# One DLRM tower with a three-layer CIN: layer 0's last 40 pairs as one stacked f32r product, its shifted rows copied in other pieces, and TensorE turning the identity at the start

## The chip, the cores and the metric

The kernel runs on one core of one Trainium2 chip. The metric is the device time of one execution in microseconds (us), lower is better. Engines: TensorE (PE, its weight loads PEld), VectorE (DVE), ScalarE (ACT), GpSimd (POOL) and SyncE (SP), which issues most transfers.

## What is computed

39 table rows of 16 numbers are looked up for each of 512 samples (e, 512 x 39 x 16). Three layers of outer products follow (CIN), each summed over the 16 numbers, and a small MLP:

```python
def _cin_layer(X0, Xi, W, b):
    H = W.shape[0]
    F0_, Fi = (X0.shape[1], Xi.shape[1])
    Wr = W.reshape(H, F0_, Fi)
    return jnp.einsum('hjk,bjd,bkd->bhd', Wr, X0, Xi) + b[None, :, None]
...
for W, b in Ws:
    Xi = _cin_layer(X0, Xi, W, b)
    res.append(Xi.sum(axis=2))
...
h = jnp.maximum(h @ W_top1 + b_top1, 0.0)
h = jnp.maximum(h @ W_top2 + b_top2, 0.0)
y = h @ W_top3
```

## The kernel before

**Tiling.** The 512 samples are 64 tiles of 8 samples (8 x 16 = 128 columns each), four tiles to a quad, 16 quads. For every quad the gathered rows are turned on TensorE into x0 (fields on the partitions, 512 columns). Layer 0 multiplies each pair of fields once: as W0 enters symmetrically there are 780 pairs, and the kernel lays them in seven chunks. Chunk c is the elementwise product of xa (x0's rows three times over, each copy rotated by seven more) with a window of x0 that begins c rows lower; six chunks have 117 rows and the last 78. Each chunk is one fp32 product on TensorE that adds into one PSUM bank, ps_x1 (`layer0`, L901).

**Who makes a chunk.** SP's queue copies the rows inside SBUF: three transfers make xa (`share_rows`, L305), six cut the windows (`cut_window`, L310). POOL multiplies them, one instruction for a chunk (`multiply`, L423); before its second chunk of a quad it waits until all windows of that quad have landed. For the first quad, DVE makes the products: of the first tile's 128 columns in PSUM after shift matmuls (L937, L942, L953), of the other 384 columns after transfers (`share_rest` L274, `cut_rest` L278, `multiply_rest` L773).

**Layers 1 and 2.** For each tile, layer 1 runs in ten groups of up to four fields; each group is three f32r products (high by high, high by low, low by high; L976 to L978) into one of five PSUM banks. ACT empties seven of the groups (L606) and DVE three (L795, L797), each scaled by x0; DVE sums them in an early and a late reduction (L804, L812), and from quad 2 on POOL adds some of them first (`add_groups`, L428), which the early reduction waits for. Layer 2 is folded into sums per sample (`sum_d`, L993) after group 6 of the next tile, and is finished at the end.

**The order of the work** is written out by hand. Each engine runs its own stream in order; tables say behind which group (tile of the quad, group) a step stands. Layer 0 of the next quad stands behind groups of this quad:

```python
MULTIPLIED_IN = {(0, 0): [2], (0, 1): [3], (1, 0): [4], (1, 1): [5], (2, 0): [6]}
MULTIPLIED_AHEAD = {(3, 1): [0, 1]}
REPEATED_IN = (1, 1)
TURNED_AFTER, KEPT_AFTER = (2, 4), (2, 6)
THIRD_TURNED_AFTER, THIRD_KEPT_AFTER = (3, 1), (3, 3)
SUMMED_AFTER = {(0, 2): 0, (0, 5): 1, (0, 8): 2, (1, 1): 3, (1, 8): 4, (2, 8): 5, (3, 2): 6}
```

In one round for quad q, SP waits for x0 of q, issues the three shares and six windows, then lays out the gathered rows of quad q+1 (`lay_out`, 16 small copies, L297), then moves some weights. POOL repeats the laid-out rows (`repeat_rows`, L411 and L413), and TensorE turns them (`turn_rows`, L870); for quad 3 this turn stands behind group 1 of quad 1's last tile.

Of the kernel before, what the change touches and what calls it, by code (L numbers as in the profile page):

```python
# [26 lines left out]
CHUNKS = -(-SHIFTS // SPC)  # L27
REP = SPC * F
XROWS = REP + CHUNKS - 1
# [47 lines left out]
SUMMED_AFTER = {(0, 2): 0, (0, 5): 1, (0, 8): 2, (1, 1): 3, (1, 8): 4, (2, 8): 5, (3, 2): 6}  # L77
THIRD_SUMMED_AFTER = {(0, 4): 0, (0, 7): 1, (0, 9): 2, (1, 2): 3, (1, 8): 4, (2, 8): 5, (3, 2): 6}
SECOND_SUMMED_AFTER = {(1, 9): 0, (2, 1): 1, (2, 3): 2, (2, 5): 3, (2, 7): 4, (3, 0): 5, (3, 2): 6}

# [32 lines left out]
SYM = F + CHUNKS - 1  # L113
# [16 lines left out]
def chunk_rows(c):  # L130
    return F * sum(c + CHUNKS * a < SHIFTS for a in range(SPC))


def build(nc, dense_ctx, ids, bases, table, W_top1, b_top1, W_top2, b_top2, W_top3, W0, b0, W1, b1, W2, b2, out):
# [8 lines left out]
    with ExitStack() as ctx:  # L143
# [42 lines left out]
        g_lo = [x[:, par, :] for par in range(2) for x in (x1_hi, x1_lo)]  # L186
        xt = sb("xt", [P, 2, QT, F])
# [16 lines left out]
        w0_sym = flat_prod[:, 0:CHUNKS * REP]  # L204
# [17 lines left out]
        pick = flat_g[:, sym_at + SYM * F:sym_at + SYM * F + REP]  # L222
# [15 lines left out]
        first_moved, first_z = sem("first_moved"), sem("first_z")  # L238
# [50 lines left out]
        def _(sp):  # L289
# [10 lines left out]
            def share_rows(q, landed):  # L300

                wait(sp, z_made, CHUNKS * q)
                for a in range(SPC):
                    at = -CHUNKS * a % F
                    sp.dma_start(xa[F * a:F * (a + 1), :], x0[at:at + F, q % 2, :]).then_inc(landed, 16)  # L305

            def cut_window(q, c, landed):
                wait(sp, z_used, CHUNKS * (q - 1) + c + 1)
                n = chunk_rows(c)
                sp.dma_start(bz[0:n, c, :], x0[c:c + n, q % 2, :]).then_inc(landed, 16)  # L310
# [11 lines left out]
            for a in range(SPC):  # L322
                share_rest(sp, a)
            for c in range(1, CHUNKS, 2):
                cut_rest(sp, c)

# [19 lines left out]
            for q in range(1, QUADS):  # L346
                sp.wait_ge(x0_made, q + 1)
                share_rows(q, shared[q % 2])
                for c in range(1, CHUNKS):
                    cut_window(q, c, cut[q % 2])  # L350
                if q + 1 < QUADS:
                    lay_out(q + 1)
                if 0 <= q - 2 < W2_PARTS:
# [29 lines left out]
        def _(pool):  # L383
# [31 lines left out]
            def multiply(q, c):  # L415
                if c == 0:
                    wait(pool, shared[q % 2], 16 * SPC * ((q + 1) // 2))
                    wait(pool, z_used, CHUNKS * (q - 1) + 1)
                if c == 1:
                    wait(pool, cut[q % 2], 16 * (CHUNKS - 1) * ((q + 1) // 2))  # L420
                r = chunk_rows(c)
                window = bz[0:r, c, :] if c else x0[0:r, q % 2, :]
                nc.gpsimd.tensor_tensor(bz[0:r, c, :], window, xa[0:r, :], ALU.mult).then_inc(z_made, 1)  # L423
# [94 lines left out]
        def _(act):  # L518
# [25 lines left out]
            def keep_turn(n):  # L544
# [6 lines left out]
                elif what == "w0":  # L551
                    c = 4 * g
                    full = [x for x in range(c, min(c + 4, CHUNKS)) if chunk_rows(x) == REP]
                    if c + 4 >= CHUNKS:
                        r = chunk_rows(CHUNKS - 1)
                        nc.scalar.copy(w0t[0:r, CHUNKS - 1, :], bank[0:r, len(full) * H:(len(full) + 1) * H])
                    dst = w0t[0:REP, c:c + len(full), :]
                    src = bank[0:REP, 0:len(full) * H].rearrange("p (c h) -> p c h", h=H)
# [22 lines left out]
            nc.scalar.copy(xa[0:REP, 0:P], ps_g[0:REP, 0:P]).then_inc(first_xa, 1)  # L581
            nc.scalar.copy(rest, turned[:, :, 1:, :]).then_inc(x0_made, 1)
            act.wait_ge(x0_made, 1)
            for c in range(2, CHUNKS, 2):
# [9 lines left out]
            def keep_rest_x1():  # L594
                act.wait_ge(z_used, CHUNKS)
                nc.scalar.activation(x1_hi[:, 0, P:], ps_x1[:, P:], ACT.Identity,
                                     bias=b0_col[:, 0:1]).then_inc(x1_hi_made, 1)

# [18 lines left out]
            for T in range(TILES):  # L617
# [47 lines left out]
        def _(dve):  # L665
# [8 lines left out]
            for a in range(SPC):  # L674
                at = -CHUNKS * a % F
                ins = nc.vector.tensor_copy(pick[:, F * a:F * (a + 1)], ident[:, at:at + F])
            ins.then_inc(pick_made, 1)
# [414 lines left out]
```

## Time and profile before

| | |
|---|---|
| median of 3 runs | 684.32 us (683.29 to 684.53) |
| the profiled execution | 682.85 us |
| its span, and what lies around it | 681.0 us, 1.85 us |
| granted TensorE clock over the span | 0.997 |
| busy, share of the span: PE, ACT, DVE, POOL | 97%, 83%, 75%, 65% |

An engine's busy time tells how much it had to do, not who sets the end. That is read from the chain of waits and from the idle time ahead of an instruction with its releaser in brackets. Times in the rows are us from the span's start; the state of TensorE's clock stands as a share of 2.4 GHz.

### The profile page before, as it was taken

To read this page: it belongs to the slowest core of one execution; us is meant where nothing else is said; L and a number is where in the kernel's file an instruction comes from. 1 tells how busy PE (TensorE), PEld (TensorE's weight loads), DVE (VectorE), ACT (ScalarE), POOL (GpSimd) and SP (SyncE) were. 2 spreads that over 40 slices of the span, in tenths; PEclk is the share of its full clock that TensorE was granted. 3 is DMA by queue.
4 is the path that set the end of the run, shared out by engine and by line. 5 is a ranking of instruction groups with operands and counts; after the bars stand their busy time and mean duration, and the time that the engine had idled before them with its cause. 6 is when DMAs were issued, how large, how long until landed. Compare 5 with 4: busy or idle time off the path is not lost.

```text
span 681.0 us, 10371 instructions
## 1 busy us (share of the span) xinstructions
PE 658.8 (97%) x2686; PEld 487.0 (72%) x2686; DVE 513.1 (75%) x984; ACT 568.1 (83%) x1997; POOL 444.6 (65%) x437
## 2 busy tenths in 40 slices
PE   4799989999999999999999999999999999999998
PEld 3666766677777777777777777777777777777683
DVE  5587977687787778777777877777877777888780
ACT  3686968798898989898988888898989898999672
POOL 6667473887778877787777788787877646333000
PEclk9899999999999999999999999999999999999999
DMA  7231143231423333333312213031313131004300
GB/s 212 77 98 8 29 97 106 40 97 8 145 50 106 89 95 98 69 98 68 97 9 59 45 24 79 7 98 6 98 6 98 5 109 67 1 1 145 155 1 0
DMA packets 107532, 46.02 MB, mean 68 GB/s; under 512 B 80897, under 2 KB 92941, under 8 KB 107474
## 3 DMA queue, kind: packets, MB, share of 16 engines
q1 hardware_dynamic: 101427, 42.82, 23.9%
q0 software_dynamic: 5120, 1.29, 2.4%
q10 hardware_dynamic: 927, 1.26, 0.7%
q8 instruction: 21, 0.34, 0.2%
q14 instruction: 37, 0.30, 0.1%
HBM read 13.81 MB, written 5.24 MB: 28 GB/s over the span
## 4 chain that ended last, share of the span: by engine, by line
PE 79%; ACT 1%; issue 0%; DVE 0%; POOL 0%; DVEq 0%; ACTq 0%
PE ps_y L976 18%; PE ps_y L978 18%; PE ps_y L977 18%; PE ps_x L901 11%; PE ps_g L993 4%; PE ps_tr L870 1%; PE ps_y L1039 1%; PE ps_y L1038 1%; PE ps_y L1037 1%; ACT prod L606 1%; PE ps_y L1051 1%; PE ps_y L987 1%; PE ps_tr L878 1%; PE ps_tr L891 1%; PE ps_tr L987 0%
## 5 line engine op out<-in xcount | busy, mean ns | idle before, releaser
L606 ACT ACTIVATE prod<-ps_y,xt 128x128 f32<-128x128 f32 x1792 | 495.0, 433 | 74.2 <-PE ps_y L978 64.9
L976 PE MATMUL ps_y<-w_hi,x_hi 128*128 128x512 f32 (+1 forms) x640 | 312.3, 488 | 4.4 <-DVE prod L797 2.7
L978 PE MATMUL ps_y<-w_hi,x_lo 128*128 128x512 f32 (+1 forms) x640 | 249.0, 389 | 0.0
L977 PE MATMUL ps_y<-w_lo,x_hi 128*128 128x512 f32 (+1 forms) x640 | 248.9, 389 | 0.0
L428 POOL TENSOR_TENSOR prod<-prod 128x512 f32<-128x512 f32 x112 | 144.7, 1292 | 100.4 <-ACT prod L606 98.6
L797 DVE SCALAR_TENSOR_TENSOR prod<-ps_y,xt,prod 128x128 f32<-128x128 f32 x576 | 165.0, 344 | 49.7 <-PE ps_y L978 49.5
L399 POOL DMA_INDIRECT rows<-in_table,index x160 | 154.1, 963 | 53.2 <-issue 27.1
L804 DVE TENSOR_REDUCE prod<-prod 128x128 f32<-128x1536 f32 (+1 forms) x64 | 120.6, 1884 | 63.7 <-ACT prod L606 63.7
L976 PEld LDWEIGHTS ps_y<-w_hi,x_hi 128*128 128x128 f32 x640 | 120.5, 188 | 57.6 <-issue 23.2
L977 PEld LDWEIGHTS ps_y<-w_lo,x_hi 128*128 128x128 f32 x640 | 120.7, 189 | 48.5 <-issue 25.0
L423 POOL TENSOR_TENSOR room<-room 117x512 f32<-117x512 f32 (+1 forms) x105 | 135.4, 1293 | 19.2 <-DMA room<-room 19.1
L978 PEld LDWEIGHTS ps_y<-w_hi,x_lo 128*128 128x128 f32 x640 | 120.4, 188 | 25.8
L812 DVE TENSOR_REDUCE x<-prod 128x128 f32<-128x1536 f32 x64 | 112.0, 1750 | 13.3 <-ACT prod L606 10.8
L901 PE MATMUL ps_x<-room,w0t 117*128 117x512 f32 (+1 forms) x210 | 108.2, 595 | 2.7 <-POOL room L423 2.5
L901 PEld LDWEIGHTS ps_x<-room,w0t 117*128 117x128 f32 (+1 forms) x210 | 38.4, 189 | 11.1 <-POOL room L423 3.4
L993 PE MATMUL ps_g<-bd,x 128*128 128x320 f32 x128 | 44.8, 431 | 0.0
L795 DVE TENSOR_SCALAR prod<-ps_y,xt 128x128 f32<-128x128 f32 x128 | 38.6, 344 | 1.1 <-PE ps_y L978 1.0
L615 ACT COPY g_all<-ps_g 128x320 f32<-128x320 f32 x64 | 31.4, 491 | 3.3 <-PE ps_g L993 3.3
L993 PEld LDWEIGHTS ps_g<-bd,x 128*128 128x128 f32 x128 | 24.0, 188 | 6.1 <-DVE x L812 0.5
L650 ACT CAST g_hi<-g_all 128x512 fp32r<-128x512 f32 x39 | 23.9, 621 | 4.5 <-PE ps_y L1039 2.3
L715 DVE TENSOR_TENSOR bd<-ps_tr,mask 128x1248 f32<-128x1248 f32 x16 | 23.2, 1448 | 0.0
L870 PEld LDWEIGHTS ps_tr<-ident,emb_room 128*123 128x123 f32 x64 | 15.7, 312 | 3.9 <-DVE emb_room L751 2.9
(118 smaller groups left out, 319.8 us busy)
## 6 DMA issues: line engine op xcount, KB each, us to landing
room<-room SPq DMA_DIRECT2D x75, 234.0 KB
room<-room SPq DMA_DIRECT2D x45, 78.0 KB
emb_room<-rows SPq DMA_DIRECT2D x168, 5.0 KB
rows<-in_table,index POOLq DMA_INDIRECT x160
w_hi_dram<-g_all SPq DMA_DIRECT2D x5, 512.0 KB, 5.0
w_lo_dram<-g_all SPq DMA_DIRECT2D x5, 512.0 KB, 6.0
room<-room SPq DMA_DIRECT2D x15, 156.0 KB
g_all<-in_L_rec_W SPq DMA_DIRECT2D x9, 256.0 KB, 6.4
```

Of the source, the lines that this page charges most:

```text
L399: pool.indirect_dma_start(out=rows[0:n, q % 2, g, :], out_offset=None, in_=table, in_offset=bass.IndirectOffsetOnAxis(ap=index[0:n, q % 2, ...
L423: nc.gpsimd.tensor_tensor(bz[0:r, c, :], window, xa[0:r, :], ALU.mult).then_inc(z_made, 1)
L428: nc.gpsimd.tensor_tensor(prod[:, SLOT[a]:SLOT[a] + 2], prod[:, SLOT[a]:SLOT[a] + 2], prod[:, SLOT[b]:SLOT[b] + 2], ALU.add).then_inc(pool ...
L606: ins = nc.scalar.activation(prod[:, SLOT[k] + m // 2, :, m % 2], ps_y[:, g % YBANKS, m * H:(m + 1) * H], ACT.Copy, scale=xt[:, q % 2, ti, ...
L797: ins = nc.vector.scalar_tensor_tensor(out=a, in0=y, scalar=x, in1=a, op0=ALU.mult, op1=ALU.add)
L804: nc.vector.tensor_reduce(prod[:, BIASED, :, 0], prod[:, EARLY if T >= FREE_QUADS * QT else EARLY_FIRST].rearrange("p n h l -> p h n l"), ...
L812: nc.vector.tensor_reduce(x2[:, T % 2, :], prod[:, LATE[T % 2]].rearrange("p n h l -> p h n l"), AX_XY, ALU.add).then_inc(reduced, 1)
L901: nc.tensor.matmul(ps_x1[:], w0t[0:r, c, :], bz[0:r, c, :], start=c == 0, stop=c == CHUNKS - 1).then_inc(z_used, 1)
L976: nc.tensor.matmul(y, hi, w1_hi[:, cols], start=True, stop=False)
L977: nc.tensor.matmul(y, hi, w1_lo[:, cols], start=False, stop=False)
L978: nc.tensor.matmul(y, lo, w1_hi[:, cols], start=False, stop=True).then_inc(y_made, 1)
L993: nc.tensor.matmul(ps_g[:, 0:(F + 1) * TB], x2[:, T % 2, :], bd[:, T // QT % 2, T % QT].rearrange("p j b -> p (j b)"), start=True, stop=Tr ...
```

## The change

**Chunks.** x0 and xa get all 128 rows. xa's fourth part (rows 117 to 127) is x0 from field 21 on. Chunks 0 to 3 now have 128, 127, 126 and 125 rows, chunks 4 and 5 have 117, and the 40 pairs that are left are a seventh chunk, LAST, made of four runs of ten rows on either side. A window of over 117 rows is cut in two transfers (0 to 117, and the rest). So SP issues for a quad 4 shares, 8 windows and 8 runs, where it issued 3 and 6.

**Stacking, from quad 4 on.** ACT rounds LAST's products to f32r (`split_last`, behind group 4 of the quad's second tile), DVE takes the rest of them (behind that tile's last group), SP copies both so that 120 rows stand under each other (high, high, low), and TensorE multiplies them in one f32r product by weights that stand as high, low, high. Quads 0 to 3 multiply LAST's 40 rows in fp32.

**The start.** DVE makes two more small selection matrices; TensorE makes seven shifts and one pick where it made six and one; and it turns the identity 16 times, eight times when the weights are turned and eight times after the first gather has landed.

```diff
+STEP = 6
+CHUNKS = STEP + 1
+LAST = STEP
+EXTRA, EXTRA_CHUNKS = 21, 4
+RUN = 10
+RUNS = [(11, 29), (11, 30), (11, 31), (11, 32)]
+LEFT_ROWS = RUN * len(RUNS)
...
-MULTIPLIED_IN = {(0, 0): [2], (0, 1): [3], (1, 0): [4], (1, 1): [5], (2, 0): [6]}
+MULTIPLIED_IN = {(0, 0): [LAST], (0, 1): [2], (1, 0): [3], (1, 1): [4], (2, 0): [5]}
+FOURTH_MULTIPLIED_IN = {(0, 0): [2], (0, 1): [3], (1, 0): [LAST], (1, 1): [4], (2, 0): [5]}
...
-SUMMED_AFTER = {(0, 2): 0, (0, 5): 1, (0, 8): 2, (1, 1): 3, (1, 8): 4, (2, 8): 5, (3, 2): 6}
+SUMMED_AFTER = {(0, 2): 0, (0, 8): 1, (1, 1): 2, (1, 8): 3, (2, 5): 4, (2, 8): LAST, (3, 2): 5}
+FOURTH_SUMMED_AFTER = {(0, 4): 0, (0, 7): 1, (0, 9): 2, (1, 2): 3, (1, 8): LAST, (2, 8): 4, (3, 2): 5}
...
+STACKED_FROM = 4
+SPLIT_LAST_AFTER = (1, 4)
...
+def window_parts(c):
+    n = chunk_rows(c)
+    return [(0, REP)] + ([(REP, n)] if n > REP else [])
...
+def share_parts():
+    return [(F * a, F * (a + 1), -STEP * a % F) for a in range(SPC)] + [(REP, P, EXTRA)]
...
+            def load_runs(q, landed):
+                if q - 1 >= STACKED_FROM:
+                    sp.wait_ge(z_lo_made, q - STACKED_FROM)
+                else:
+                    sp.wait_ge(z_used, CHUNKS * (q - 1) + summed(q - 1).index(LAST) + 1)
+                for n, (l, r) in enumerate(RUNS):
+                    at = slice(RUN * n, RUN * (n + 1))
+                    sp.dma_start(left[at, :], x0[l:l + RUN, q % 2, :]).then_inc(landed, 16)
+                    sp.dma_start(bz[at, LAST, :], x0[r:r + RUN, q % 2, :]).then_inc(landed, 16)
+
+            def stack(q):
+                sp.wait_ge(z_lo_made, q - STACKED_FROM + 1)
+                sp.dma_start(z_stack[LEFT_ROWS:2 * LEFT_ROWS, :].bitcast(F32),
+                             z_stack[0:LEFT_ROWS, :].bitcast(F32)).then_inc(z_stacked, 16)
+                sp.dma_start(z_stack[2 * LEFT_ROWS:, :].bitcast(F32), z_low.bitcast(F32)).then_inc(z_stacked, 16)
...
                 share_rows(q, shared[q % 2])
-                for c in range(1, CHUNKS):
+                for c in range(1, LAST):
                     cut_window(q, c, cut[q % 2])
+                load_runs(q, runs_ld[q % 2])
                 if q + 1 < QUADS:
                     lay_out(q + 1)
...
+                if q >= STACKED_FROM:
+                    stack(q)
...
+                if c == LAST:
+                    wait(pool, runs_ld[q % 2], 16 * 2 * len(RUNS) * ((q + 1) // 2))
...
+                    if STACKED_FROM <= q + 1 < QUADS and (ti, g) == SPLIT_LAST_AFTER:
+                        split_last(q + 1)
...
+            nc.vector.tensor_copy(chunk_cols[:, 0:STEP, REP:P], sym_rows(EXTRA, STEP, P - REP))
+            for n, (l, r) in enumerate(RUNS):
+                v, u = max(l, r % F), min(l, r % F)
+                ins = nc.vector.tensor_copy(chunk_cols[:, LAST, RUN * n:RUN * (n + 1)], sym_rows(F * v + u, 1, RUN)[:, 0, :])
...
+                if ti == SPLIT_LAST_AFTER[0] and STACKED_FROM <= q + 1 < QUADS:
+                    n = q + 1 - STACKED_FROM
+                    dve.wait_ge(z_hi_made, n + 1)
+                    wait(dve, z_stacked, 32 * n)
+                    nc.vector.tensor_tensor(z_low, bz[0:LEFT_ROWS, LAST, :], z_stack[0:LEFT_ROWS, :].bitcast(F32),
+                                            ALU.subtract).then_inc(z_lo_made, 1)
...
+                if c == LAST and q >= STACKED_FROM:
+                    pe.wait_ge(w0_stacked, 32)
+                    pe.wait_ge(z_stacked, 32 * (q - STACKED_FROM + 1))
+                    w, z = w0_stack[:], z_stack
...
+            def stay_awake():
+                for _ in range(8):
+                    nc.tensor.transpose(ps_tr[:, 0:P], ident[:], ident[:])
+
+            stay_awake()
+            pe.wait_ge(gathered[0], 16 * GATHERS)
+            stay_awake()
+            pe.wait_ge(regrouped_dve, 1)
             turn_rows(0)
```

## Rows read from the trace of the kernel before

**Rows 1.** The page, busy time by engine over the whole span.

```profile
PE 658.8 (97%) x2686; PEld 487.0 (72%) x2686; DVE 513.1 (75%) x984; ACT 568.1 (83%) x1997; POOL 444.6 (65%) x437
```

**Rows 2.** Windows: stretch, length, busy us and instructions, granted clock, DMA share, GB/s.

```profile
130.00:560.00 430.00, 430.00 (x1778) 324.35 (x1778) 334.16 (x652) 382.42 (x1391) 333.36 (x317) 1.00 0.28 66
```

**Rows 3.** Timeline of PE around two layer 0 products of one quad.

```profile
305.52 1.02 PE L901 MATMUL ps_x<-room,w0t 117*128 117x512 f32 x2
...
306.62 0.39 PE L977 MATMUL ps_y<-w_lo,x_hi 128*128 128x512 f32 x1
306.86 0.39 PE L978 MATMUL ps_y<-w_hi,x_lo 128*128 128x512 f32 x1
...
314.73 1.02 PE L901 MATMUL ps_x<-room,w0t 117*128 117x512 f32 x2
```

**Rows 4.** Timeline of ACT and DVE in the same quad.

```profile
319.91 1.15 ACT L606 ACTIVATE prod<-ps_y,xt 128x128 f32<-128x128 f32 x4 [0.46 <-PE ps_y L978]
...
305.28 0.68 DVE L847 TENSOR_TENSOR g_all<-ps_tr,g_all 128x512 fp32r<-128x512 f32 x1
```

**Rows 5.** Timeline of SP's queue: start, time of all issues of the group, line, count.

```profile
330.55 2.50 SPq L305 DMA_DIRECT2D room<-room  x3
...
345.94 10.59 SPq L297 DMA_DIRECT2D emb_room<-rows  x16
367.33 2.49 SPq L305 DMA_DIRECT2D room<-room  x3
```

**Rows 6.** Line L377, late weight loads: issue time in ns, least, median, most.

```profile
L377 SPq DMA_DIRECT2D w_hi<-w_hi_dram x5: 319/320/343, 621.4 to 627.5; - x5
```

**Rows 7.** Timeline of DVE in the first 36 us.

```profile
2.11 0.35 DVE L676 COPY g_all<-ident 128x39 f32<-128x39 f32 x3
...
19.39 0.32 DVE L749 COPY emb_room<-emb_room 128x312 f32<-128x312 f32 x1 [0.18 <-ACT emb_room L284]
...
34.89 1.12 DVE L773 TENSOR_TENSOR room<-room 117x384 f32<-117x384 f32 x2
```

**Rows 8.** Timeline of SP's queue in the first three quads.

```profile
22.62 2.58 SPq L274 DMA_DIRECT2D room<-room  x3
25.24 2.52 SPq L278 DMA_DIRECT2D room<-room  x3
...
56.85 11.51 SPq L297 DMA_DIRECT2D emb_room<-rows  x16
...
82.98 4.80 SPq L310 DMA_DIRECT2D room<-room  x6
87.88 11.38 SPq L297 DMA_DIRECT2D emb_room<-rows  x16
```

**Rows 9.** Timeline of PE: turn of quad 0, tile 1's start, two steps of quad 1.

```profile
19.85 1.16 PE L870 MATMUL ps_tr<-ident,emb_room 128*123 128x128 f32 x4 [2.66 <-DVE emb_room L751]
...
40.69 0.51 PE L976 MATMUL ps_y<-w_hi,x_hi 128*128 128x512 f32 x1 [0.79 <-DVE x_lo L778]
...
92.91 1.12 PE L901 MATMUL ps_x<-room,w0t 117*128 117x512 f32 x2 [0.29 <-POOL room L423]
...
104.64 0.94 PE L870 MATMUL ps_tr<-ident,emb_room 128*123 128x128 f32 x4
```

**Rows 10.** Timeline of POOL in quads 1, 2 and a later one.

```profile
69.69 0.44 POOL L411 COPY emb_room<-emb_room 128x312 f32<-128x312 f32 x1 [3.99 <-DMA emb_room<-rows]
...
91.56 7.51 POOL L423 TENSOR_TENSOR room<-room 117x512 f32<-117x512 f32 x6 [1.58 <-DMA room<-room]
...
101.67 0.45 POOL L411 COPY emb_room<-emb_room 128x312 f32<-128x312 f32 x1
...
120.57 1.29 POOL L423 TENSOR_TENSOR room<-room 117x512 f32<-117x512 f32 x1 [4.44 <-DMA room<-room]
...
307.62 1.30 POOL L428 TENSOR_TENSOR prod<-prod 128x512 f32<-128x512 f32 x1 [1.12 <-ACT prod L606]
```

**Rows 11.** Window ahead of the first tile, same columns as rows 2.

```profile
21.00:27.00 6.00, 5.35 (x33) 5.13 (x32) 2.25 (x7) 1.84 (x6) 4.56 (x5) 0.72 0.38 93
```

More of the change, by code:

```diff
@@ L130, in chunk_rows @@
 def chunk_rows(c):
-    return F * sum(c + CHUNKS * a < SHIFTS for a in range(SPC))
+    return LEFT_ROWS if c == LAST else P - c if c < EXTRA_CHUNKS else REP
+def window_parts(c):
+    n = chunk_rows(c)
+    return [(0, REP)] + ([(REP, n)] if n > REP else [])
+WINDOWS = sum(len(window_parts(c)) for c in range(1, LAST))
+def share_parts():
+    return [(F * a, F * (a + 1), -STEP * a % F) for a in range(SPC)] + [(REP, P, EXTRA)]
 def build(nc, dense_ctx, ids, bases, table, W_top1, b_top1, W_top2, b_top2, W_top3, W0, b0, W1, b1, W2, b2, out):
@@ L321, in _ @@
             sp.wait_ge(x0_made, 1)
-            for a in range(SPC):
-                share_rest(sp, a)
-            for c in range(1, CHUNKS, 2):
+            for part in share_parts():
+                share_rest(sp, part)
+            for c in range(1, LAST, 2):
                 cut_rest(sp, c)
+            for n, (l, r) in enumerate(RUNS):
+                at = slice(RUN * n, RUN * (n + 1))
+                sp.dma_start(left[at, P:], x0[l:l + RUN, 0, P:]).then_inc(first_runs, 16)
+                sp.dma_start(bz[at, LAST, P:], x0[r:r + RUN, 0, P:]).then_inc(first_runs, 16)
             def load_w2(n):
@@ L498, in between @@
                 if q + 1 < QUADS:
-                    for c in MULTIPLIED_IN.get((ti, part), ()):
+                    for c in (MULTIPLIED_IN if q + 1 >= STACKED_FROM else FOURTH_MULTIPLIED_IN).get((ti, part), ()):
                         multiply(q + 1, c)
@@ L552, in keep_turn @@
                     c = 4 * g
-                    full = [x for x in range(c, min(c + 4, CHUNKS)) if chunk_rows(x) == REP]
+                    full = range(c, min(c + 4, LAST))
                     if c + 4 >= CHUNKS:
[L555 to L558, printed above, removed]
+                        r = chunk_rows(LAST)
+                        nc.scalar.copy(w0t[0:r, LAST, :], bank[0:r, len(full) * H:(len(full) + 1) * H])
+                    dst = w0t[:, c:c + len(full), :]
+                    src = bank[:, 0:len(full) * H].rearrange("p (c h) -> p c h", h=H)
                 else:
@@ L580, in _ @@
             act.wait_ge(first_xa_moved, 1)
-            nc.scalar.copy(xa[0:REP, 0:P], ps_g[0:REP, 0:P]).then_inc(first_xa, 1)
+            nc.scalar.copy(xa[:, 0:P], ps_g[:, 0:P]).then_inc(first_xa, 1)
             nc.scalar.copy(rest, turned[:, :, 1:, :]).then_inc(x0_made, 1)
             act.wait_ge(x0_made, 1)
-            for c in range(2, CHUNKS, 2):
+            for c in range(2, LAST, 2):
                 cut_rest(act, c)
```

161 lines of the change are left out of this document (103 added, 58 removed).

## The prediction

> **What bounds the kernel now.** I read the page's busy shares first, then the windows, the timeline of TensorE with what ended its idle time, and last the timelines of SP's queue, POOL and DVE. TensorE is busy for 658.8 of 681.0 us [rows 1]. That alone shows no bound, but from 130 to 560 us it is busy for all 430.00 us at full clock, while ACT is busy for 382 of them and the others for less [rows 2]. So from quad 3 on an instruction taken from TensorE's stream is time gained, as long as nobody then comes late for it. In the first 130 us the reader is to see the opposite: TensorE's waits in quads 0 to 2 end with a DMA or with POOL and DVE, which had waited for one [rows 9, 10]. There SP's queue sets the pace, and SP's queue is where the change puts most of its new instructions.
>
> **The gain.** A layer 0 product of 512 columns is two fp32 passes. It starts at 305.52; the second product behind it, at 306.62, comes 1.10 us later, where f32r products follow each other by 0.24 (306.62 to 306.86) [rows 3]. So it costs 1.10 - 0.24 = 0.86 us, and stacked as one f32r product 0.24. That saves 0.62 us in each of quads 4 to 15: 12 x 0.62 = 7.4 us. The fp32 products of quads 0 to 3 keep their number and columns; more rows cost no columns.
>
> **What hides the stacking.** ACT's copy costs about what its other full-width work does and stands where ACT next waits 0.46 us for TensorE [rows 4], so about 0.1 us of lateness is left, five PSUM banks deep. If that cover went, ACT would empty group 6 late. DVE's subtraction is priced by the same operation at L847, 0.68 us [rows 4]. Behind it stand the spread of the next quad and the tile's late reduction, on which `sum_d` in group 6 of the next tile waits, most of a tile later. SP's two stacking copies come after the next quad's layout and are needed almost a tile later; only the weight transfers queue behind them. I take all this as nothing.
>
> **The price of a small transfer** decides the rest, and no row has it. SP issues the 16 layout copies of 5 KB in 10.59 us, 0.66 each; the 78 KB shares take 2.50/3 = 0.83, the windows 4.80/6 = 0.80 [rows 5, 8]. A plain weight load takes 0.32 [rows 6], about 0.36 with the gap to the next. A run is 20 KB inside SBUF and lies nearer to the 5 KB copy, so I take 0.66, with 0.36 and 0.83 as the ends. The Trainium skill (DMA: Bandwidth & Descriptors, Rules for kernel authors) says that small transfers should be coalesced, as under 64 KB one pays mostly overhead. By that rule the eight runs have the wrong shape, and the time would come out nearer to the first rival below. The layout copies do overlap their landings, so in these rows it is the issue that repeats.
>
> **What the start loses** (at 0.66):
> - *First rows.* DVE makes about five more small copies for W0, at 0.35/3 = 0.12 [rows 7]: 0.6 us ahead of regrouping quad 0. DVE then waited 0.18 us for ACT anyway, so 0.4 us reach the chain. The selection matrices are made while DVE waits for weights: nothing.
> - *Tile 1.* After x0, SP issues six large transfers (22.62 to 27.76, 5.14 us [rows 8]) and eleven small ones, 7.26 us: from 22.62 + 0.4 it ends at 35.4. A layout landed 1.33 us behind its last issue (68.36 to 69.69 [rows 8, 10]), so the last chunk's rows stand at 36.7 and its product, 0.56 us, ends at 37.3. Before, that chain ended at 36.0 [rows 7]. The spread, the early reduction and x1_lo follow on DVE, and TensorE waited for x1_lo at 40.69 [rows 9]. Loss 1.3 us (0.4 to 3.3).
> - *Quad 1, second chunk of the next quad.* POOL waited 1.58 us for the windows and TensorE 0.29 for POOL [rows 9, 10]. The windows' last issue comes 4 x 0.66 - 0.80 = 1.8 us later, but the large ones drain while the small ones are issued. Between 0 and 1.8 I take 0.9.
> - *Quad 3's rows.* The layout followed the windows at once (87.88) and ended at 99.26 [rows 8]. It now stands behind 12 more transfers and one less: 12 x 0.66 - 0.80 = 7.1 us. It ends at 106.4, lands at 107.7, and POOL's repeat (0.45 us [rows 10]) ends at 108.1. TensorE wants these rows at 104.64 + 0.9 = 105.5 [rows 9]. Loss 2.6 us (0.1 to 4).
> - *Quad 3's second chunk.* POOL already waited 4.44 us for windows here [rows 10], with little of it reaching TensorE: 0.5 (0 to 0.9).
> - *The turned identity.* The clock averages 0.72 between 21 and 27 us [rows 11]: of its two levels, 56% of 6 us at 1.2 GHz, which lost 0.56 x 6 x 0.5 = 1.7 us. Ahead of it TensorE had idled for 2.66 us [rows 9]. The turns fill most of that gap, so they bring 0 to 1.7 us on the first tile. I count 0, since the end of tile 0 now hangs on the last chunk's rows and not on TensorE. The Trainium skill (TensorE: Matmul & The Clock Gate, Part 4) says that transposes do not count as busy for the clock in the same way; by it the clock falls all the same. The sum is equal by both.
>
> Loss 1.3 + 0.9 + 2.6 + 0.5 = 5.3 us; gain 7.4. Left: 2.1 us. The profiled execution took 682.85 us, 681.0 of span and 1.85 around it; the median of the runs is 684.32, 1.5 above it. Taken from the median: **682.2 us**.
>
> **What must hold in every later quad.** The shares start at 330.55 [rows 5]. At 0.66 they last 2.50 + 0.66, the windows 5 x 0.80 + 3 x 0.66 = 6.0, the runs 5.3: the runs land at 330.55 + 14.5 + 1.33 = 346.3. POOL now makes LAST first, then an addition, then chunk 2, three steps of 1.3 [rows 10]: 350.2. TensorE wants chunk 2 behind (1, 1). Before, chunk 3 stood there, at 314.73 [rows 3], a period of 36.78 later (330.55 to 367.33) at 351.5, less the gain 350.9. So 0.7 us are to spare.
>
> **Rivals.**
> - *The runs come late (slower).* Each 0.1 us on a small issue moves chunk 2 by 1.2 us, so beyond 0.66 + 0.7/12 = 0.72 us TensorE waits in front of (1, 1) in twelve quads. At 0.75 it is 0.4 x 12 = 5 us, and the start loses 2.3 more: 684.3 + 5.3 + 2.3 + 5 - 7.4 = 689.5. At the share's 0.83 it is 1.3 x 12 = 16, the start loses 10 in all: 703. For it: runs and shares are copies of the same rows. Against: they are a quarter of the size. Chance 0.36. The Trainium skill's rule on small transfers (DMA: Bandwidth & Descriptors) points the same way.
> - *Short issues (faster).* At 0.36 only the 0.4 of DVE and 0.1 of the layout are left of the losses: 684.3 - 7.4 + 0.5 = 677.4. For it: plain two-dimensional transfers went out in 0.32. Against: those came from DRAM, and no group of copies inside SBUF went out faster than 0.66 each [rows 5]. Chance 0.26.
> - *The f32r product saves nothing*, as a hidden weight load or a wait at the stacked rows takes the 0.62 us back in every quad: 684.3 + 5.3 = 689.6. Against it stand 1778 products and turns without a gap [rows 2]. Chance 0.04.
>
> **How the numbers follow.** The forecast has 0.34; its own range is 679.5 to 685, from the bounds of its four losses. A measurement of this kernel can tell about 0.2%, 1.4 us, from no change. Of the forecast two thirds lie below 682.9, with the short issues 0.23 + 0.26: faster 0.48. A quarter of it and little of the rivals lie within 1.4 us: 0.12. Slower has the rest, 0.40. The range goes from 676, the gain without losses and some of the clock's, to 695, a price of 0.78 in the first rival. Above it some 0.13 are left, below 0.05.
>
> **What would show it.** Right: LAST's product in quads 4 to 15 as one 120-row f32r instruction, next product 0.24 us behind; SP's queue with 0.66 for a run; tile 1 of quad 0 starting near 42; a wait of TensorE of some 2.6 us for quad 3's rows near 106, ended by POOL's repeat; none from 140 to 560. Wrong: idle TensorE in front of (1, 1) with POOL's product as its releaser, POOL waiting for a DMA ahead of LAST; or a run's issue far from 0.66. If tile 1 starts before 40.7, the last chunk's rows were not what held it, and the clock's share counts.

## The result and the profile after

The changed kernel takes 706.76 us (703.88 to 708.86), the kernel before 684.53 beside it: a ratio of 1.0316 (95% interval 1.0294 to 1.0338). That is slower, where 682.2 was forecast. The profiled execution took 702.13 us with a span of 699.9, and the sums over waits below are made within it. The eleven executions of the changed kernel took 702.13 to 708.86 us with granted clocks of 0.995 down to 0.983 over the span, and the profiled one is the shortest, so these sums stand 4.6 us below the median. Lines of the changed kernel: `layer0` L1032, layer 1 L1118 to L1120, `turn_rows` L995, POOL's products L507 and additions L512, shares L357, windows L380, runs L367 and L368, layout L350.

The page, busy time by engine:

```profile
PE 655.9 (94%) x2692; PEld 480.1 (69%) x2692; DVE 519.2 (74%) x1015; ACT 571.3 (82%) x2010; POOL 444.3 (63%) x437
```

The windows (columns as in [rows 2]):

```profile
130.00:560.00 430.00, 413.07 (x1718) 308.10 (x1719) 327.04 (x639) 374.18 (x1361) 333.82 (x317) 1.00 0.30 69
```

The waits of TensorE: who waited for what, us in total, times, longest.

```profile
PE ps_x L1032 <- POOL room L507: 24.1, 16, 3.3
```

Against [rows 1] TensorE is busy 2.9 us less, but between 130 and 560 us, where it never stood still [rows 2], 17 us are now idle. Sixteen waits for POOL's products hold 24.1 us. Where they lie, the timeline of TensorE shows:

```profile
42.87 0.50 PE L1118 MATMUL ps_y<-w_hi,x_hi 128*128 128x512 f32 x1 [1.22 <-DVE x_lo L892]
54.87 1.12 PE L1032 MATMUL ps_x<-room,w0t 127*128 127x512 f32 x2 [1.08 <-POOL room L507]
99.34 1.12 PE L1032 MATMUL ps_x<-room,w0t 127*128 127x512 f32 x2 [3.32 <-POOL room L507]
112.68 0.72 PE L995 MATMUL ps_tr<-ident,emb_room 128*128 128x128 f32 x4
131.48 1.12 PE L1032 MATMUL ps_x<-room,w0t 127*128 127x512 f32 x2 [1.56 <-POOL room L507]
...
338.46 0.63 PE L995 MATMUL ps_tr<-ident,emb_room 128*128 128x128 f32 x4
338.85 0.48 PE L1118 MATMUL ps_y<-w_hi,x_hi 128*128 128x512 f32 x1
...
342.95 0.40 PE L1032 MATMUL ps_x<-g_hi,w_stack 120*128 120x512 f32 x1
343.19 0.40 PE L1118 MATMUL ps_y<-w_hi,x_hi 128*128 128x512 f32 x1
...
362.35 0.40 PE L1120 MATMUL ps_y<-w_hi,x_lo 128*128 128x512 f32 x1
364.62 1.12 PE L1032 MATMUL ps_x<-room,w0t 126*128 126x512 f32 x2 [1.88 <-POOL room L507]
365.18 0.80 PE L1118 MATMUL ps_y<-w_hi,x_hi 128*128 128x512 f32 x1
365.82 0.40 PE L1119 MATMUL ps_y<-w_lo,x_hi 128*128 128x512 f32 x1
```

The stacked product works as meant: the next product comes 0.24 us behind it. But chunk 2 (126 rows), whose place is behind group 1 of the quad's second tile (the wait "in front of (1, 1)" of the forecast), waits 1.88 us, and so it does in eleven quads from quad 5 on, 0.7 to 2.4 us each. Such a wait costs more than the idle time in its bracket: 362.35 to 365.82 is 3.47 us, where product, two passes and product follow each other in 0.24 + 1.10 [rows 3]; so 2.13 us are lost for a bracket of 1.88.

What is late is read on SP's queue and POOL ahead of 364.62. SP's queue:

```profile
343.10 3.53 SPq L357 DMA_DIRECT2D room<-room  x4
346.67 6.30 SPq L380 DMA_DIRECT2D room<-room  x8
353.02 0.73 SPq L367 DMA_DIRECT2D g_hi<-room  x1
353.79 0.73 SPq L368 DMA_DIRECT2D room<-room  x1
...
358.37 0.72 SPq L368 DMA_DIRECT2D room<-room  x1
359.38 10.57 SPq L350 DMA_DIRECT2D emb_room<-rows  x16
```

POOL in the same quad:

```profile
355.73 1.30 POOL L507 TENSOR_TENSOR room<-room 127x512 f32<-127x512 f32 x1 [3.09 <-DMA room<-room]
...
358.13 1.30 POOL L512 TENSOR_TENSOR prod<-prod 128x512 f32<-128x512 f32 x1
360.53 1.29 POOL L507 TENSOR_TENSOR room<-room,g_hi 40x512 f32<-40x512 f32 x1 [1.10 <-ACT prod L697]
...
362.06 1.28 POOL L512 TENSOR_TENSOR prod<-prod 128x512 f32<-128x512 f32 x1
363.30 1.27 POOL L507 TENSOR_TENSOR room<-room 126x512 f32<-126x512 f32 x1
```

A run keeps the queue for 0.72 us and the next follows 0.04 later: 0.76, not 0.66. The last is out at 359.1; 1.4 us later LAST's product starts. The profile names ACT as its releaser. But what ACT had released was the addition ahead of it, which ended at 359.43 (358.13 + 1.30), and LAST's product waits for its runs alone: it is the DMA. Addition and chunk 2 follow with gaps under 0.3 us, and TensorE starts 0.05 us behind them.

**Where the 19 us of span come from.** The `sum_d` of quad 3's first tile starts at 169.64 before and 178.77 after, that of the last tile at 631.55 and 650.42. So 9.1 us are lost up to quad 3, where the four losses of the forecast gave 5.3, and 9.7 behind it, where it had a gain. Those 9.7 are the eleven waits, 16.4 us, with 0.25 more around each, less 7.4 for the stacked products and less 11 x 0.31 for the turns (below), together 8.3; the other 1.4 are not found in these rows. The stretch between these two `sum_d`, 461.9 us before and 471.6 after, leaves the start out, and the experiments are compared by it too.

### The profile page after: what moved, and what is told of

The parts are those of the page before. It is cut to its first block, busy times and chain, and to the rows that moved or that the text cites. A ratio compares the mean times of both kernels' runs of the same rounds, so it can differ in the third digit from the quotient of the medians.

```text
span 699.9 us, 10664 instructions
## 1 busy us (share of the span) xinstructions
PE 655.9 (94%) x2692; PEld 480.1 (69%) x2692; DVE 519.2 (74%) x1015; ACT 571.3 (82%) x2010; POOL 444.3 (63%) x437
## 4 chain that ended last, share of the span: by engine, by line
PE 55%; POOL 14%; SPq 13%; DMA 7%; issue 5%; ACT 4%; DVE 1%; POOLq 0%; ACTq 0%; DVEq 0%
PE ps_y L1118 12%; PE ps_y L1120 11%; PE ps_y L1119 11%; PE ps_x L1032 9%; SPq L380 8%; POOL room L507 7%; DMA room<-room 6%; POOL prod L512 4%; ACT prod L697 3%; PE ps_g L1135 3%; POOL rows L481 2%; SPq L357 2%; PE ps_y L1181 1%; PE ps_y L1180 1%; PE ps_y L1179 1%
## 5 line engine op out<-in xcount | busy, mean ns | idle before, releaser
L1118 PE MATMUL ps_y<-w_hi,x_hi 128*128 128x512 f32 (+1 forms) x640 | 307.3, 480 | 5.3 <-DVE prod L911 3.0
L1120 PE MATMUL ps_y<-w_hi,x_lo 128*128 128x512 f32 (+1 forms) x640 | 249.4, 390 | 0.0
L512 POOL TENSOR_TENSOR prod<-prod 128x512 f32<-128x512 f32 x112 | 144.8, 1293 | 68.3 <-ACT prod L697 66.9
L1118 PEld LDWEIGHTS ps_y<-w_hi,x_hi 128*128 128x128 f32 x640 | 120.7, 189 | 58.0 <-issue 19.7
L507 POOL TENSOR_TENSOR room<-room 128x512 f32<-128x512 f32 (+2 forms) x90 | 115.7, 1288 | 48.7 <-DMA room<-room 48.6
L1120 PEld LDWEIGHTS ps_y<-w_hi,x_lo 128*128 128x128 f32 x640 | 120.6, 188 | 26.1
L1032 PE MATMUL ps_x<-room,w0t 117*128 117x512 f32 (+5 forms) x186 | 98.1, 608 | 24.3 <-POOL room L507 24.1
L1032 PEld LDWEIGHTS ps_x<-room,w0t 117*128 117x128 f32 (+5 forms) x186 | 33.2, 191 | 37.7 <-POOL room L507 30.2
L507 POOL TENSOR_TENSOR room<-room,g_hi 40x512 f32<-40x512 f32 x15 | 19.2, 1281 | 15.6 <-DMA room<-room 13.4
```

Of the source, the lines that this page charges most:

```text
L507: nc.gpsimd.tensor_tensor(bz[0:r, c, :], window, left if c == LAST else xa[0:r, :], ALU.mult).then_inc(z_made, 1)
L512: nc.gpsimd.tensor_tensor(prod[:, SLOT[a]:SLOT[a] + 2], prod[:, SLOT[a]:SLOT[a] + 2], prod[:, SLOT[b]:SLOT[b] + 2], ALU.add).then_inc(pool ...
L1032: nc.tensor.matmul(ps_x1[:], w, z, start=c == 0, stop=c == summed(q)[-1]).then_inc(z_used, 1)
L1118: nc.tensor.matmul(y, hi, w1_hi[:, cols], start=True, stop=False)
L1120: nc.tensor.matmul(y, lo, w1_hi[:, cols], start=False, stop=True).then_inc(y_made, 1)
```

## The experiments

**LAST later.** POOL makes LAST at (1, 0), behind chunks 2 and 3, instead of at (0, 0) ahead of them, as quad 3 has it:

```diff
-MULTIPLIED_IN = {(0, 0): [LAST], (0, 1): [2], (1, 0): [3], (1, 1): [4], (2, 0): [5]}
+MULTIPLIED_IN = {(0, 0): [2], (0, 1): [3], (1, 0): [LAST], (1, 1): [4], (2, 0): [5]}
```

> Theory A (chunk 2 stands behind LAST on POOL, and LAST behind the eight runs on SP's queue): with LAST made two steps later by POOL, behind chunks 2 and 3, TensorE's waits in front of (1, 1) go, 18.0 us in twelve quads, and the time falls from 706.8 to about 689 (687 to 692). Theory B (the eight windows are late, so chunk 1 and all behind it): the waits stay, 704 or more. Theory C (the stacking chain of ACT, DVE and SP has no room): the waits move to the stacked product behind (2, 8), 700 or more.

Measured: 691.48 us, ratio 1.0101 (1.0066 to 1.0135), and one wait of 1.6 us for POOL is left from 130 to 560 us, in quad 3, instead of 16.8 us. So the chain through LAST's rows holds chunk 2. Five waits for DVE's products came up instead, 2.4 us together. POOL's and DVE's timelines ahead of one of them:

```profile
315.15 1.30 POOL L507 TENSOR_TENSOR room<-room 127x512 f32<-127x512 f32 x1 [3.44 <-DMA room<-room]
...
320.34 1.29 POOL L512 TENSOR_TENSOR prod<-prod 128x512 f32<-128x512 f32 x1
...
321.72 1.75 DVE L918 TENSOR_REDUCE prod<-prod 128x128 f32<-128x1536 f32 x1 [3.78 <-issue]
```

DVE's early reduction starts 0.09 us behind the end of POOL's second addition, and it does so ahead of all five. That addition stands behind chunks 1 and 2, and chunk 1 had waited 2.8 to 3.4 us for its windows. So the windows are the next bound. With all repairs below, a semaphore for each window among them, these waits were gone.

**Two more copies** of ten rows ahead of the runs:

```diff
+                for n in range(2):
+                    sp.dma_start(spare[RUN * n:RUN * (n + 1), :], x0[11:11 + RUN, q % 2, :]).then_inc(landed, 16)
                 for n, (l, r) in enumerate(RUNS):
...
```

> Two more copies of ten rows to a spare place ahead of the runs, 0.765 us each on SP's queue. Theory A: LAST and chunk 2 come 1.5 us later in each of twelve quads, 706.8 + 18 = 725, all of it as TensorE's wait in front of (1, 1). Theory B: the runs are not what POOL waits for longest, so under 3 us more, 707 to 710.

Measured: 738.88 us, ratio 1.0797 (1.0758 to 1.0836): more than either theory. TensorE's waits for POOL grew from 24.1 to 41.3 us, and another loss joined them. TensorE's timeline of one quad:

```profile
381.66 2.08 PE L1036 MATMUL ps_x<-room,w0t 126*128 126x512 f32 x2 [3.86 <-POOL room L511]
382.74 1.42 PE L1122 MATMUL ps_y<-w_hi,x_hi 128*128 128x512 f32 x1
383.96 0.63 PE L1123 MATMUL ps_y<-w_lo,x_hi 128*128 128x512 f32 x1
```

and the windows around it:

```profile
381.00:387.00 6.00, 5.34 (x11) 3.49 (x11) 4.88 (x9) 2.80 (x11) 5.01 (x5) 0.50 0.26 11
```

TensorE stood still for 3.86 us, and then its clock was at 1.2 GHz. The product behind the wait took 1.30 to 2.08 us instead of 1.12 in nine of the twelve quads from quad 4 on, and the mean clock is 0.97 from 130 to 560 us, where the changed kernel has 1.00. Between the two `sum_d` this execution takes 31.0 us more than the changed kernel's: the twelve waits are 17.5 of them, and the other 13.5 go with the lower clock. Ahead of that stretch it loses 5.9 us, of which 3.4 are a wait for quad 3's rows at 114.33.

**Fewer runs.** From quad 5 on the four left sides are not copied:

```diff
-                    sp.dma_start(left[at, :], x0[l:l + RUN, q % 2, :]).then_inc(landed, 16)
+                    if q <= STACKED_FROM:
+                        sp.dma_start(left[at, :], x0[l:l + RUN, q % 2, :]).then_inc(landed, 16)
...
```

> The changed kernel with four of the eight runs left out from quad 5 on (the left sides are not copied again, so LAST's products of these quads are of old rows); POOL's and TensorE's work stays as it is. Theory A (it is the issues on SP's queue ahead of chunk 2 that make TensorE wait in front of (1, 1)): four issues are 4 x 0.765 = 3.06 us, more than the wait of 1.0 to 2.4, so these waits vanish from quad 5 on, 16.8 us of waits less, 706.8 - 17 = 690 us. Rival B (POOL is late because LAST's product stands ahead of chunk 2, whenever its rows land): the waits stay within 0.3 us of what they were, 703 to 707.

Measured: 689.09 us, ratio 1.0055 (1.0036 to 1.0073); LAST's products are of old rows here, so only the time counts. The waits fell to 5.8 us from 130 to 560, not to nothing: POOL now waits 3.48 us for the windows at 353.39 and then needs until 361.07 for chunk 1, two additions, LAST and chunk 2. With four of the eight runs gone, that chain from the windows on is the next bound, 0.3 to 1.1 us behind the time at which TensorE wants chunk 2.

**What sets a copy's price.** The kernel before, with spare copies behind each quad's windows, of eight, 16, 32 and 64 rows in one quad, of 11, 13, 39 and 40 in the next, a single one of 117, 112 and 120 in the three behind, and of ten eight times in most:

```diff
+                for n in SPARES[q]:
+                    sp.dma_start(spare[at:at + n, :], x0[0:n, q % 2, :]).then_inc(spared[q % 2], 16)
+                    at += n
...
```

> The kernel before with small copies inside SBUF to a spare place behind the windows, eight of ten rows in quads 1 to 3, other sizes later; no product needs them. The prediction's step on quad 3's rows: the layout of quad 3 comes 8 x 0.765 = 6.1 us later, 3.4 us of it were spare, so TensorE waits 2.7 us for the turn of quad 3 and the time is 684.5 + 2.7 = 687.2. Rival: that layout was not close, 684.5. Later quads: nothing in either. The price of an issue: 0.72 whatever the rows if it is a price for any copy that does not spread over all 16 engines, and about 0.4 for 16, 32, 64 and 112 rows; more for fewer engines if it grows with the engines left out; 0.6 to 0.7 for all if it is the price of any copy inside SBUF.

Measured: 689.97 us, ratio 1.0088 (1.0059 to 1.0116), with one wait of 2.8 us for quad 3's rows, about half of the 5.9 us that it loses; the rest is open. The issues of the two quads one by one, on SP's queue:

```profile
156.32 0.75 SPq L362 DMA_DIRECT2D g_hi<-room  x1
157.11 0.58 SPq L362 DMA_DIRECT2D g_hi<-room  x1
157.74 0.59 SPq L362 DMA_DIRECT2D g_hi<-room  x1
158.37 0.59 SPq L362 DMA_DIRECT2D g_hi<-room  x1
...
193.92 0.75 SPq L362 DMA_DIRECT2D g_hi<-room  x1
194.71 0.77 SPq L362 DMA_DIRECT2D g_hi<-room  x1
195.52 0.74 SPq L362 DMA_DIRECT2D g_hi<-room  x1
196.31 0.72 SPq L362 DMA_DIRECT2D g_hi<-room  x1
```

The first copy of a group takes somewhat longer than those behind it, so like is compared with like: behind the first, 16, 32 and 64 rows cost 0.58 to 0.59, but 13, 39 and 40 rows 0.72 to 0.77, and ten rows 0.72. Alone in their quads, 112 rows took 0.68, and 117 and 120 rows 0.76 and 0.79. Not the bytes set the price, but whether the rows divide by 16. The Trainium skill (DMA: Bandwidth & Descriptors, Why a DMA increments its semaphore by 16 and not by 1) says that a copy runs on the largest number of engines up to 16 that divides its rows, and that the queue itself makes up the count where this is less than 16. That rows which divide by 16 are the cheaper ones agrees with it; these runs do not show which step of the queue takes the time.

**Sixteen rows** in each run of the changed kernel:

```diff
-                    at = slice(RUN * n, RUN * (n + 1))
-                    sp.dma_start(left[at, :], x0[l:l + RUN, q % 2, :]).then_inc(landed, 16)
-                    sp.dma_start(bz[at, LAST, :], x0[r:r + RUN, q % 2, :]).then_inc(landed, 16)
+                    at = slice(16 * n, 16 * (n + 1))
+                    sp.dma_start(wide[at, :], x0[l:l + 16, q % 2, :]).then_inc(landed, 16)
+                    sp.dma_start(bz[at, LAST, :], x0[r:r + 16, q % 2, :]).then_inc(landed, 16)
```

> The changed kernel with 16 rows instead of ten in each of the eight runs of quads 1 to 15, everything else as it is (the runs are laid 16 rows apart, so LAST's 40 rows are other products than the reference's). In the experiment with spare copies a copy of 8 to 13 or 39 rows kept SP's queue for 0.72 to 0.77 us and one of 16, 32 or 64 rows for 0.58 to 0.59. Theory A (the price goes by whether the count of rows divides by 16, not by the bytes): a run costs 0.59 + 0.04, eight of them end 8 x 0.13 = 1.0 us earlier though each carries 60% more, the wait in front of (1, 1) falls from about 1.5 to 0.5 us in twelve quads and the start gains 1 us: 706.8 - 13 = 694 us. Rival B (more bytes cost more, or the price of these copies is another here): run issues of 0.72 or more, 706 us or more.

Measured: 696.13 us, ratio 1.018 (1.0158 to 1.0202); LAST holds other products than it should here, so only the time counts. A run takes 0.589 us instead of 0.717 (medians), although it carries 60% more. The median falls by 10.6 us and the stretch between the two `sum_d` by 6.9; the waits for chunk 2 that are left are 0.4 to 1.6 us.

**x0 sooner.** Chunk 4's product behind group 7 instead of group 5 of the third tile:

```diff
-SUMMED_AFTER = {(0, 2): 0, (0, 8): 1, (1, 1): 2, (1, 8): 3, (2, 5): 4, (2, 8): LAST, (3, 2): 5}
+SUMMED_AFTER = {(0, 2): 0, (0, 8): 1, (1, 1): 2, (1, 8): 3, (2, 7): 4, (2, 8): LAST, (3, 2): 5}
```

> The changed kernel with chunk 4's product on TensorE behind group 7 instead of group 5 of the third tile, out of the way between the turn of the next rows and ACT's copy of x0. In the kernel before that turn began 4.10 us ahead of the shares, in the changed one 4.64. Theory A: x0, the shares and so chunk 2 come 0.54 us earlier, the wait in front of (1, 1) falls from 1.5 to about 1.0 in twelve quads, 6 us less: 700.5 us. Rival B (the shares wait for something else): shares at the same distance of 4.6 from the turn, 706 us.

Measured: 695.01 us, ratio 1.016 (1.0138 to 1.0181), 11.8 us less than the changed kernel, twice what was expected; the stretch between the two `sum_d` is 8.5 us shorter. The turn now stands at 336.80 and the shares at 340.57: 3.77 us instead of 4.64, and 4.10 before [rows 5]. ACT empties group 6 ahead of its copy of x0, and group 6 had waited for chunk 4.

**A semaphore for each window**, so that POOL's chunk 1 need not wait for all eight transfers:

```diff
-                if c == 1:
-                    wait(pool, cut[q % 2], 16 * WINDOWS * ((q + 1) // 2))
+                if 0 < c < LAST:
+                    wait(pool, cut[q % 2][c], 16 * len(window_parts(c)) * ((q + 1) // 2))
```

> The changed kernel with a semaphore for each window, so that POOL's chunk 1 waits for window 1 alone and no longer for all eight window transfers. In quads 1 to 3 TensorE waited 1.08, 3.32 and 1.56 us for chunk 1. Theory A: these shrink by about 4.5 us together, but in quad 2 the rows of quad 3 (repeat behind the layout, behind the runs) are then late by up to 2.9 us, as in the kernel without the turned identity; the waits in front of (1, 1) stay at 1.5, as LAST and its runs set them. 702 to 705 us. Rival B (the steady wait hangs on the windows): chunk 2 comes earlier in all quads, 690 us or less.

Measured: 704.48 us, ratio 1.0313 (1.0284 to 1.0341), no difference. The three waits for chunk 1 vanished, those for chunk 2 stayed (16.0 us in twelve quads), and one for quad 3's rows came up:

```profile
111.74 1.11 PE L995 MATMUL ps_tr<-ident,emb_room 128*128 128x128 f32 x4 [4.99 <-POOL emb_room L495]
```

**The turned identity.** Once the changed kernel without it, once with ordinary products in its place:

```diff
-            stay_awake()
-            pe.wait_ge(gathered[0], 16 * GATHERS)
-            stay_awake()
-            pe.wait_ge(regrouped_dve, 1)
             turn_rows(0)
...
-                    nc.tensor.transpose(ps_tr[:, 0:P], ident[:], ident[:])
+                    nc.tensor.matmul(ps_tr[:, 0:P], ident[:], ident[:], start=True, stop=True)
```

> The changed kernel without the 16 turns of the identity. The prediction's step: nothing (706.8 within 1.5), with tile 1 of quad 0 starting at 42.9 as before, and the clock at half from 22.0 to 25.4 in both. Rival: the turns kept the clock up for longer than it shows, and without them it falls earlier or stays down longer; 708 to 709.

> The changed kernel with the 16 turns of the identity as 16 ordinary products with the identity of the same size. Theory A (what kind of instruction keeps TensorE busy there makes no difference to the time, as tile 1 waits for the last chunk's rows): 703 to 708 us whatever the clock does between 21 and 27 us. Rival B (products hold the clock where turns do not, and the first tile ends earlier for it): granted clock 1.00 between 21 and 27 us where it was 0.72, and about 1.7 us less.

Measured without the turns: 702.46 us, ratio 1.0279 (1.023 to 1.0328), whose interval overlaps the changed kernel's; and one run of 705.28 with the products. Granted clock between 21 and 27 us: 0.72 with the turns, 1.00 without them, 1.00 with the products. Over all profiles the clock fell between 21 and 27 us in three of seven kernels with the turns and in four of seven without any (in a fifth of these right behind, from 27 to 30), so this is no proof for either; the time shows no gain.

**128 turned rows** in the kernel before, and nothing else:

```diff
-XROWS = REP + CHUNKS - 1
+XROWS = P
```

> The kernel before with one part of the change: 128 instead of 123 rows are turned into x0 (the other five are not used). In the kernel before the four turns of a quad keep TensorE's stream for 0.70 us (326.45 to 327.15) and a weight load of 123 columns takes 0.32; in the changed kernel 0.39 us (338.46 to 338.85) and 0.21 with 128 columns. Theory A (a second gain that the forecast did not see): 0.31 us for each of the 13 quads in which nothing hides it, 4 us, so 680 us. Rival B (the difference belongs to what stands beside the turn, or ACT's copy of 128 rows gives it back): 684 within 1 us.

Measured: 679.12 us, ratio 0.9933 (0.9911 to 0.9955). One constant makes the kernel before 5.5 us faster by the medians. Its weight loads of the turn, from the view of line 870 (least, median and most, in ns):

```profile
L870 PEld LDWEIGHTS ps_tr<-ident,emb_room x64: 196/207/218, 21.0 to 544.8; 128*128 128x128 f32 x64
```

and the same line of the kernel before:

```profile
L870 PEld LDWEIGHTS ps_tr<-ident,emb_room x64: 299/321/321, 19.9 to 547.5; 128*123 128x123 f32 x64
```

Five columns more are loaded in two thirds of the time, and the four turns of a quad keep TensorE's stream for 0.39 us (325.83 to 326.22). In the kernel before they take 0.70:

```profile
326.45 0.94 PE L870 MATMUL ps_tr<-ident,emb_room 128*123 128x128 f32 x4
327.15 0.48 PE L976 MATMUL ps_y<-w_hi,x_hi 128*128 128x512 f32 x1
```

The Trainium skill (TensorE: Matmul & The Clock Gate, LDWEIGHTS) has the load's time grow with the columns, by which 123 would be the cheaper; here the measurement decides. The Trainium skill (TensorE: Matmul & The Clock Gate, Weight-path perf modes) ties a faster load to 128 weights, though for inputs other than fp32; these are fp32. Only these two widths were run, so why 128 is faster stays open. The trace, of an execution of 686.57 us with the clock at 0.89 behind the last `sum_d`, shows 2.8 of the 5.5 us, between the two `sum_d`; the rest is not shown.

**All repairs together:** LAST later, a semaphore for each window, chunk 4 behind group 7, no turned identity, and three moves: quad 2's runs behind quad 3's layout, and in the first tile, on DVE, the spread ahead of the last chunk and x1_lo ahead of the early reduction.

```diff
-                load_runs(q, runs_ld[q % 2])
+                if q != 2:
+                    load_runs(q, runs_ld[q % 2])
                 if q + 1 < QUADS:
                     lay_out(q + 1)
+                if q == 2:
+                    load_runs(q, runs_ld[q % 2])
...
             repeat_rows(3)
+            multiply(2, LAST)
...
                     multiply_rest(5)
+                    spread(0)
                     multiply_rest(6)
-                    spread(0)
+                    split_rest_x1()
...
-                    split_rest_x1()
                     sum_x1(0)
```

> All repairs together: LAST's product later on POOL, a semaphore for each window, chunk 4's product behind group 7, quad 3's layout ahead of quad 2's runs, no turned identity, and on DVE in the first tile the spread ahead of the last chunk and x1_lo ahead of the early reduction. Theory A: LAST later alone gave 691.5; the waits for chunk 1 fall by 4 to 5 us, tile 1 starts near 41 instead of 42.9 (2 us), quad 3's rows are in time: 684 to 686 us, and a gain over the kernel before (684) only if the DVE waits of some 2.4 us in later quads go too. Rival B (the losses of the start are DVE's and POOL's added work and not waits for transfers): 689 to 692.

Measured: 682.12 us, ratio 0.9973 (0.9959 to 0.9986). From 130 to 560 us one wait of 0.4 is left, for DVE at 156.13. But quad 2's own runs came too late behind the layout, and the clock fell:

```profile
113.06 2.07 PE L1036 MATMUL ps_x<-room,w0t 40*128 40x512 f32 x2 [5.41 <-POOL room L510]
```

**Without stacking**, on top of these repairs:

```diff
-STACKED_FROM = 4
+STACKED_FROM = QUADS
```

> All repairs together, with LAST's 40 rows as two fp32 passes in all quads, as in quads 0 to 3 (ACT's copy, DVE's subtraction, SP's two copies and the stacked product of 12 quads are gone). Theory A (the gain term of the forecast was right): 12 x 0.62 = 7.4 us more than with the stacked product, 682.1 + 7.4 = 689.5. Rival B (the stacked product's preparation takes some of it back on DVE or ACT): 683 to 687.

Measured: 693.48 us, ratio 1.0131 (1.0112 to 1.0151): 11.4 us more, not 7.4. TensorE around LAST's fp32 product:

```profile
340.13 0.33 PE L1121 MATMUL ps_y<-w_hi,x_lo 128*128 128x384 f32 x1
340.39 1.12 PE L1037 MATMUL ps_x<-room,w0t 40*128 40x512 f32 x2
341.44 0.50 PE L1119 MATMUL ps_y<-w_hi,x_hi 128*128 128x512 f32 x1
341.78 0.40 PE L1120 MATMUL ps_y<-w_lo,x_hi 128*128 128x512 f32 x1
```

TensorE's weight loads, here and ahead of a product of 78 rows in the kernel before, which started at 334.06:

```profile
340.39 0.29 PEld L1037 LDWEIGHTS ps_x<-room,w0t 40*128 40x128 f32 x2 [0.25 <-issue]
...
333.83 0.42 PEld L901 LDWEIGHTS ps_x<-room,w0t 78*128 78x128 f32 x2
```

From 340.13 to the second product behind it are 1.65 us, where a preceding product of 384 columns takes 0.18 and product and two passes 1.10 [rows 3]: 0.37 more. The weight load of 40 rows began with the product itself at 340.39, not under its predecessor, where that of 78 rows began 0.23 ahead of its own. So fp32 at 40 rows costs 1.23 us, and stacking saves 0.99 against that (12 x 0.99 = 11.9, as the stretch between the two `sum_d` shows it) and 0.62 against the 78 rows of before.

**Runs on POOL's queue:** all repairs, and six of quad 2's eight runs issued by POOL behind its products:

```diff
...
+            copy_runs(pool, 2, runs_sw, RUNS[:3])
...
```

> All repairs together, with six of quad 2's eight runs issued on POOL's queue behind its own products instead of on SP's behind quad 3's layout. With all repairs TensorE waited 5.41 us for LAST of quad 2, at 113.06, and ran the product at half clock (2.07 us for 1.1). Theory A (SP's queue): SP's last two runs go out at about 105.5 and land near 107, LAST is made by 108.3, the wait falls to about 0.7 us: 682.1 - 5 to 6 = 676.5. Rival B (POOL's issues, about 1 us each, push its repeat of quad 3's rows behind the time at which TensorE wants them): 680 to 683.

Measured: 675.81 us, ratio 0.9892 (0.9861 to 0.9923): 1.1% faster than the kernel before. POOL issued a run in 0.50 to 0.59 us, and the wait of 5.41 became 0.80:

```profile
108.32 1.12 PE L1046 MATMUL ps_x<-room,w0t 40*128 40x512 f32 x2 [0.80 <-POOL room L517]
```

## Why the prediction was wrong

Two steps failed. The first is the price of a small transfer. 0.66 was taken, with 0.72 named as the point from which TensorE waits; the runs cost 0.76 with the gap to the next one, and the first rival happened. The price was read from the layout copies because they are nearest in bytes. The runs with 16 rows and the spare copies show that bytes don't count: the layout copies have 32 rows, a run has ten. The second is the time at which x0 is there and SP's round begins: the new place of chunk 4's product made it 0.54 us later in every quad, and the forecast had put that at nothing.

- **Bound:** right. Behind quad 3 what comes late for TensorE's stream is lost at once, even 0.25 us more than the wait shows.
- **Gain:** the stacked product, 0.24, is as forecast, and with runs on POOL's queue the stretch between the two `sum_d` is 9.8 us shorter than in the kernel before. A second gain was not seen: the turn of a quad keeps the stream for 0.39 us (338.46 to 338.85) instead of 0.70. The forecast counted 128 rows as free; they are cheaper than 123. And LAST's 40 rows in quads 1 to 3 cost 0.37 more each, which "more rows cost no columns" overlooked.
- **What hides the stacking:** right. With all repairs no wait for ACT or DVE came in the quads that stack, and the five for DVE with LAST later go back to POOL.
- **First rows:** 0.4 was taken; the first turn stood at 20.00, with the identity turned ahead of it, against 19.85 [rows 9]. That is too little to tell: over all the profiles it stood between 19.74 and 22.17, and at 21.32 with the spare copies, which leave the start as it was.
- **Tile 1:** 42.87 against 40.69, 2.2 us where 1.3 was taken, inside its bounds; counted from the first turn it is 2.0. The eight runs took 6.05 us to issue instead of 5.3, most of the difference.
- **Second chunk, quad 2's:** 0.9 was taken, between 0 and 1.8; it is 3.32 against 0.29 [rows 9]. POOL's chunk 1 began 11.1 us behind the first share in the kernel before (80.44 on SP's queue to 91.56 [rows 10]), and 14.2 in the changed one (83.81 to 98.03): four shares and eight windows took 10.1 us to issue instead of 7.3, and nothing drained earlier for it: chunk 1 began 4.2 us behind the last issue, where it had been 3.8.
- **Quad 3's rows:** 2.6 was taken, and no wait is seen at 112.68, but only because the wait for chunk 1 ahead of it had let the rows catch up. With that gone it is 4.99, so the term was too small and another wait hid it.
- **Quad 3's second chunk:** 0.5 was taken; 1.56 came, where the kernel before has 0.20.
- **The turned identity:** nothing was counted, and nothing was found.
- **Later quads:** 0.7 us to spare became a wait of 1.9 at 364.62, a swing of 2.6. The issues from the first share to the last run took 16.0 us instead of 14.5 (1.5, of which the runs are 0.8 and shares and windows the rest); the shares began 4.64 us behind the turn instead of 4.10 (0.54); the rest is about 0.2 by which TensorE wants chunk 2 earlier, and 0.3 for landing and POOL's steps. The second of these was no step of the forecast: it followed the order of TensorE's products for their own sake, and not what stands between the turn and the copy that starts SP's round. Chunk 4 behind group 7 takes 0.87 us out of every round, more than the 0.54 that the change had put in, and saves 8.5 us between the two `sum_d`; the runs with 16 rows take 1.0 out and save 6.9. So the price is the larger part of the loss, but not all of it.
- **The first rival** had the place and the sign, but at 0.76 it gives some 691 us (0.04 x 12 = 0.5 us in twelve quads, 5.8, and 2.6 more at the start). It missed the late x0, the start's longer waits and what a wait costs around its bracket. Even its upper end, 703 at 0.83, lies below the 706.8. And the forecast's own range, 679.5 to 685, is narrower than the bounds of its four losses, which give 677.4 to 686.9.

## What to carry to other kernels

Look for the price of a copy by the shape that it has, rows first, and not by its size: a few copies more on the queue that sets the pace cost their issue time again in every round. When a step is moved on the critical engine, ask which copy waits behind it and which queue starts from that copy. And a change that loses can hold a part that wins: here one constant, 128 rows for 123, is worth 5.5 us alone by the medians, beside the 8.9 us that the whole change brings once its waits are gone.

## What the runs showed of the hardware

- Behind the first copy of a group, a copy inside SBUF kept SP's queue for 0.58 to 0.59 us with 16, 32 or 64 rows, and for 0.72 to 0.77 with 10, 13, 39 or 40. It is not simply the dearer the fewer the rows: the window rests of 10, 9 and 8 rows in the changed kernel took 0.72, 0.70 and 0.66. POOL's queue took ten rows in 0.50 to 0.59.
- A turn with 128 columns of weights (fp32) loads them in 0.21 us, with 123 in 0.32, and four turns take 0.39 instead of 0.70 us of the stream.
- An fp32 product of 40 rows costs 0.37 us more than one of 78 or 117: its weight load does not run under the product ahead.
- A wait in the middle of the stream can cost twice: after standing still for 3.86 and 5.41 us TensorE ran at 1.2 GHz, and a product of 1.1 us took 2.1. After waits of 1.9 and 2.4 in the changed kernel it did not, nor after one of 3.05 in the kernel with two more copies; but after one of 1.80 in the kernel with a semaphore for each window it did (at 439.33, product 1.86 us, clock 0.72 from 438 to 444). So the length of the wait alone does not decide it here.
